# Attention with 32-bit scores in row tiles and each batch's finish spread over the next batch

## What was changed

Queries and keys are scaled in place as 32-bit numbers and turned as they are, four turns of 128 features for each tile of tokens. Eight heads share 128 partitions, two in each strip of 32. Keys are copied twice, each time with one head of a strip multiplied by zero (`mask`), so that a product over 32 rows gives the scores of one head; the four strips are four row tiles, and a group is the four heads of one hg in them. Rows of `w_o` are loaded in the order of heads that follows. Queries, keys and values have room for two batches. The finish of batch i-1 and the preparation of batch i+1 stand between the groups of batch i, on fixed group numbers; `OV`, `SQ` and `AT` lie in parts of `QKV` that are no longer needed. The sums use one PSUM bank (6), everything between groups another (7). The squares of the product rows and the copy of the turned tangents move from ScalarE to VectorE for all but the last batch (the squares for all). The removed lines (the functions of the stacks and the two `finish`/`attention` functions of each engine) are not shown again.

```diff
+        mask = sb("head_mask", [P, 2])
+        QT = sb("q_t", [P, 2, 2, S])
+        KT = sb("k_t", [P, 2, 2, 2, S])
+        VP = sb("v_ones", [P, 2, NT, H, 32])
         PR = sb("probs", [P, 4, 2, S])
...
+        def dead(i, n):
+            return QKV[:, i * NT:(i + 1) * NT, :, :].rearrange("p n h d -> p (n h d)")[:, n * NT * D:(n + 1) * NT * D]
+        def OV(i, j):
+            return dead(i, 0).rearrange("p (j h d) -> p j h d", j=NT, h=H)[:, j, :, :]
+        def SQ(i, j):
+            return dead(i, 1)[:, j * D:j * D + D]
+        def AT(i, j):
+            return dead(i, 2)[:, j * D:j * D + D]
+        def q_bank(i, j):
+            return j if i == 0 else 7
+        def k_bank(i, j):
+            return 4 + j if i == 0 else 7
+        def narrow_bank(i, j):
+            return (4 + j, 0) if i == B - 1 else (7, j % 2 * D)
+        def pair(i, j):
+            return i * NT + (j + 1 if i == B - 1 else j // 2 * 2 + 2)
+        def o_bank(i, j):
+            return j if i == B - 1 else 7
+        def head(hg, r):
+            return hg // 2 * 8 + 2 * r + hg % 2
...
+                rows = w_o.rearrange("(c r e d) n -> r e d c n", c=2, r=4, e=2)
+                for r in range(4):
+                    for e in range(2):
+                        sp.dma_start(Wo[e * 64 + r * HD:e * 64 + r * HD + HD, :, :], rows[r, e]).then_inc(loads, 16)
...
+                def turn_qk(i, j):
+                    pe.wait_ge(qk_scaled, i * NT + j + 1)
+                    if i and j:
+                        pe.wait_ge(q_copied, i * NT + j)
+                        pe.wait_ge(k_copied, i * NT + j)
+                    elif i > 1:
+                        pe.wait_ge(o_out, (i - 1) * NT)
+                    src = QKV[:, i * NT + j, :, :].rearrange("p h d -> p (h d)")
+                    for a in range(4):
+                        n = q_bank(i, j) if a < 2 else k_bank(i, j)
+                        mm = pe.transpose(bank(n, a * P, a * P + P), src[:, a * P:a * P + P], ident[:])
+                    mm.then_inc(qk_turned, 1)
+                def scores(g, half):
+                    i, hg, kt, m = g // 16, g // 4 % 4, g % 4, 2 * g + half
+                    if g % 16 == 0 and half == 0:
+                        pe.wait_ge(q_copied, (i + 1) * NT)
+                        pe.wait_ge(k_copied, (i + 1) * NT)
+                    if m >= 3:
+                        pe.wait_ge(probs_ready, m - 2)
+                    for r in (2 * half, 2 * half + 1):
+                        rows = slice(32 * r, 32 * r + 32)
+                        mm = pe.matmul(bank(2 * (m % 3) + r % 2), KT[rows, i % 2, hg % 2, hg // 2, kt * P:kt * P + P],
+                                       QT[rows, i % 2, hg // 2, :], start=True, stop=True)
+                    mm.then_inc(scores_mm, 1)
+                def weighted(g):
+                    i, hg, kt = g // 16, g // 4 % 4, g % 4
+                    pe.wait_ge(probs_ready, 2 * g + 2)
+                    if g % 16 == 0:
+                        pe.wait_ge(v_scaled, (i + 1) * NT)
+                    if kt == 0 and g:
+                        pe.wait_ge(o_copied, g // 4)
+                    for r in range(4):
+                        mm = pe.matmul(PS[32 * r:32 * r + 32, 6, :], VP[:, i % 2, kt, head(hg, r), :],
+                                       PR[:, (2 * g + r // 2) % 4, r % 2, :], start=(kt == 0), stop=(kt == 3),
+                                       skip_group_check=True)
+                    mm.then_inc(pv_mm, 1)
+                def turn_o(i, j):
                     pe.wait_ge(o_copied, i * 4 + 4)
+                    if i < B - 1:
+                        if j:
+                            pe.wait_ge(o_out, i * NT + j)
+                        elif i:
+                            pe.wait_ge(attn_out, i * NT)
+                    for hg in range(4):
+                        mm = pe.transpose(bank(o_bank(i, j), hg * P, hg * P + P), OT[:, hg, j * P:j * P + P], ident[:])
+                    mm.then_inc(o_turned, 1)
+                def turn_tangent(i, j):
+                    pe.wait_ge(attn_in, i * NT + j + 1)
+                    if i < B - 1:
                         if j >= 2:
+                            pe.wait_ge(attn_copied, i * NT + 2)
+                        elif i < B - 2:
+                            pe.wait_ge(q_copied, (i + 3) * NT)
+                            pe.wait_ge(k_copied, (i + 3) * NT)
+                        else:
+                            pe.wait_ge(o_out, (i + 1) * NT)
+                    n, a = narrow_bank(i, j)
+                    for k in range(2):
+                        mm = pe.transpose(bank(n, a + k * P, a + k * P + P), AT(i, j)[:, k * P:k * P + P], ident[:])
+                    mm.then_inc(attn_turned, 1)
+                def out_product(i, j):
+                    pe.wait_ge(attn_copied, i * NT + (j + 1 if i == B - 1 else NT))
+                    if i < B - 1 and j >= 2:
+                        pe.wait_ge(attn_out, i * NT + 2)
+                    n, a = (j, 0) if i == B - 1 else narrow_bank(i, j)
+                    for k in range(2):
+                        mm = pe.matmul(bank(n, a, a + D), UT[:, j, k, :], Wo[:, k, :], start=(k == 0), stop=(k == 1),
+                                       skip_group_check=True)
+                    mm.then_inc(attn_mm, 1)
+                def between(g):
+                    i, n = g // 16, g % 16
+                    if i and n < 4:
+                        turn_o(i - 1, n)
+                    if i + 1 < B and 4 <= n < 8:
+                        turn_qk(i + 1, n - 4)
+                    if i and n in (10, 11):
+                        for j in (2 * n - 20, 2 * n - 19):
+                            turn_tangent(i - 1, j)
+                    if i and n in (12, 13):
+                        for j in (2 * n - 24, 2 * n - 23):
+                            out_product(i - 1, j)
                 for j in range(NT):
+                    turn_qk(0, j)
+                for half in range(2):
+                    scores(0, half)
+                for g in range(G):
+                    if g + 1 < G:
+                        for half in range(2):
+                            scores(g + 1, half)
+                    between(g)
+                    weighted(g)
+                for j in range(NT):
+                    turn_o(B - 1, j)
+                for j in range(NT):
+                    turn_tangent(B - 1, j)
+                for j in range(NT):
+                    out_product(B - 1, j)
...
+                def square_o(i, j):
+                    act.wait_ge(o_out, i * NT + j + 1)
+                    act.activation(SQ(i, j), OV(i, j).rearrange("p h d -> p (h d)"), ACT.Square).then_inc(o_sq, 1)
+                for j in range(NT):
+                    act.wait_ge(qk_turned, j + 1)
+                    act.activation(QT[:, 0, :, j * P:j * P + P], bank(j, 0, D).rearrange("p (c t) -> p c t", c=2), ACT.Copy
+                                   ).then_inc(q_copied, 1)
+                for g in range(G):
+                    i, n = g // 16, g % 16
+                    for m in (2 * g, 2 * g + 1):
+                        act.wait_ge(scores_mm, m + 1)
+                        if g >= 2:
+                            act.wait_ge(pv_mm, g - 1)
                         act.activation(PR[:, m % 4, :, :], PS[:, 2 * (m % 3):2 * (m % 3) + 2, :], ACT.Exp,
                                        scale=1.0 / math.sqrt(HD)).then_inc(probs_ready, 1)
+                    if i and 1 <= n < 5:
+                        square_o(i - 1, n - 1)
+                    if i and n == 6:
+                        rsqrt(HR[:], SSH[:], LT[:])
+                    if i and n == 8:
+                        rsqrt(c(1), c(0), c(20))
                 for j in range(NT):
+                    square_o(B - 1, j)
+                rsqrt(HR[:], SSH[:], LT[:])
+                rsqrt(c(1), c(0), c(20))
+                for j in range(NT):
+                    act.wait_ge(attn_turned, (B - 1) * NT + j + 1)
+                    n, a = narrow_bank(B - 1, j)
+                    act.activation(UT[:, j, :, :].rearrange("p k t -> p (k t)"), bank(n, a, a + D), ACT.Copy).then_inc(attn_copied, 1)
...
+                def scale_qk(i, j):
+                    qk = QKV[:, i * NT + j, 0:2 * H, :]
+                    dve.tensor_tensor(qk, qk, HF[:, i * NT + j, 0:2 * H].unsqueeze(2).broadcast_to([P, 2 * H, HD]),
+                                      ALU.mult).then_inc(qk_scaled, 1)
                 def scale_v(i, j):
+                    dve.tensor_tensor(VP[:, i % 2, j, :, 0:HD], QKV[:, i * NT + j, 2 * H:3 * H, :],
+                                      HF[:, i * NT + j, 2 * H:3 * H].unsqueeze(2).broadcast_to([P, H, HD]), ALU.mult).then_inc(v_scaled, 1)
+                def copy_k(i, j):
+                    dve.wait_ge(qk_turned, i * NT + j + 1)
+                    n = k_bank(i, j)
+                    for e in range(2):
```

(288 more changed lines are left out.)

17 lines of the change are left out of this document (4 added, 13 removed).

## The computation

```python
q, k, v = (to_heads(plin(xm, w, b)) for w, b in ((w_q, b_q), (w_k, b_k), (w_v, b_v)))
qt, kt, vt = (logmap0(q), logmap0(k), logmap0(v))
scores = jnp.einsum('bhqd,bhkd->bhqk', qt, kt) / math.sqrt(HD)
attn = jax.nn.softmax(scores, axis=-1)
out_h = expmap0(jnp.einsum('bhqk,bhkd->bhqd', attn, vt))
attn_out = plin(from_heads(out_h), w_o, b_o)
attn_t = g_msa * logmap0(attn_out)
x = mobius_add(residual, expmap0(attn_t))
```

## The kernel as it stood

| | us |
|---|---|
| median of 3 runs | 2389.7 (2386.7 to 2391.3) |
| profiled execution, own time | 2387.7 |
| its span | 2385.9 |

### Its profile

How to read it: one execution, slowest core, us unless ns; L and a number is a source line. 1 busy time by engine, 2 the same in 40 slices (tenths; PEclk the granted TensorE clock), 3 DMA queues, 4 the chain that set the end, 5 groups by cost and what they waited for, 6 DMA issues and landing times. The chain is left out here.

```text
span 2385.9 us, 78089 instructions
## 1 busy us (share of the span) xinstructions
PE 2075.9 (87%) x32113; PEld 1689.0 (71%) x32129; DVE 1627.3 (68%) x8639; ACT 886.6 (37%) x3033; POOL 9.3 (0%) x6
## 2 busy tenths in 40 slices
PE   6627877259359999999999999999989999989998
PEld 2322333148339999999999999999877777768887
DVE  4475555654668888888888888888756555664665
ACT  1426666443532222222222222222212222255664
POOL 0000000100000000000000000000000000000000
PEclk8858988679755555555555555555569999999999
DMA  2000000100010000000000000000010000002230
GB/s 96 0 7 1 1 1 1 47 1 1 1 50 13 13 13 13 8 13 13 13 13 9 12 13 13 13 4 4 4 37 1 1 1 1 1 2 103 74 106 36
DMA packets 25485, 44.60 MB, mean 19 GB/s; under 512 B 4132, under 2 KB 17060, under 8 KB 24872
## 3 DMA queue, kind: packets, MB, share of 16 engines
q1 hardware_dynamic: 25128, 39.62, 5.0%
HBM read 37.52 MB, written 2.10 MB: 17 GB/s over the span
## 5 line engine op out<-in xcount | busy, mean ns | idle before, releaser
L1196 PE MATMUL gate_sums<-reset_parts,u_parts 128*128 128x4 f16 x6144 | 278.9, 170 | 2.7 <-DVE reset_parts L1378 0.9
L1196 PE MATMUL gate_sums<-fresh_parts,u_parts 128*128 128x4 f16 x6144 | 279.0, 170 | 2.3 <-DVE fresh_parts L1392 1.2
L1196 PEld LDWEIGHTS gate_sums<-fresh_parts,u_parts 128*128 128x128 f16 x6144 | 236.2, 106 | 48.8 <-DVE fresh_parts L1392 2.8
L1176 PE MATMUL gate_sums<-x_parts,w_x_parts 128*128 128x64 bf16 x2304 | 267.6, 230 | 0.0
L1196 PEld LDWEIGHTS gate_sums<-reset_parts,u_parts 128*128 128x128 f16 x6144 | 236.4, 106 | 27.7 <-DVE reset_parts L1378 4.7
L1253 ACT ACTIVATE r_gate<-gate_sums 128x8 f32<-128x8 f32 x512 | 90.6, 177 | 443.6 <-PE gate_sums L1196 443.6
L1196 PE MATMUL gate_sums<-state_parts,u_parts 128*128 128x4 f16 x6144 | 254.0, 168 | 0.0
L1196 PE MATMUL gate_sums<-kept_parts,u_parts 128*128 128x4 f16 x6144 | 246.6, 168 | 0.0
L1196 PEld LDWEIGHTS gate_sums<-state_parts,u_parts 128*128 128x128 f16 x6144 | 222.3, 105 | 0.0
L1196 PEld LDWEIGHTS gate_sums<-kept_parts,u_parts 128*128 128x128 f16 x6144 | 204.2, 105 | 19.4
L1258 ACT ACTIVATE candidate<-gate_sums 128x8 f32<-128x8 f32 x512 | 90.6, 177 | 214.3 <-PE gate_sums L1196 214.3
(11 more groups left out here) (425 smaller groups left out, 4233.6 us busy)
## 6 DMA issues: line engine op xcount, KB each, us to landing
e_weights_raw<-in_l SPq DMA_DIRECT2D x16, 1024.0 KB, 7.4
next_weights<-in_l SPq DMA_DIRECT2D x28, 256.0 KB, 2.7
x_tokens<-in_x SPq DMA_DIRECT2D x1, 2048.0 KB, 12.2
ff_out<-in_l SPq DMA_DIRECT2D x2, 1024.0 KB, 6.4
next_raw<-in_l SPq DMA_DIRECT2D x2, 1024.0 KB, 6.8
out_t<-xt SPq DMA_DIRECT2D x2, 1024.0 KB, 3.9
w_ada_sb<-in_l SPq DMA_DIRECT2D x1, 1536.0 KB, 6.8
w_qkv_sb<-in_l SPq DMA_DIRECT2D x1, 768.0 KB, 13.7
```

The costliest lines, as they stand in the source:

```text
L1176: pe.matmul(gate(half, g)[:, :, m, :], Wx[:, wp, k, w], XP[:, half, xp, k, :].rearrange("p (t b) -> p t b", b=B), start=False, stop=False, ...
L1196: mm = pe.matmul(out[:, m, :], U[:, u, k, w], parts[:, part, k, :], start=False, stop=last, skip_group_check=True)
```

## Expected

The prediction took TensorE's scores, weighted sums and pieces between groups, plus delayed copies, to bound the attention's stream. Savings of 68 us (stream) and 24 (start), less 1 (tail), sum to 91, giving 2298 us, range 2275 to 2345.

## Timing with the edit

The kernel now needs 3.7% less time.

| | us |
|---|---|
| median before, four runs | 2388.64 (2386.7 to 2391.3) |
| median after, four runs | 2299.77 (2299.0 to 2301.13) |
| ratio after / before | 0.9628, 95% interval 0.9611 to 0.9644 |
| span of the profiled execution | 2385.9 before, 2297.2 after |

What follows compares the result with a forecast made beforehand.

Steps and rivals of the forecast that it cites:

- Four row tiles run side by side: In the attention's score products: four row tiles overlap as the weighted sums' column tiles do, about 1.05 us a group.
- The stream of 173 us: Attention, first to last exponential: falls from 241 to about 173 us, a saving of 68.
- its first two terms: In the stream: 64 groups at 2.1 us, 134 us; turns and products between groups, 9 us in each of three batches, 27.
- The third: In the stream: VectorE, in order and nearly full, delays copies of sums by perhaps 4 us a batch, 12 us.
- Start and tail: Attention's ends: start shrinks from 38 to about 11 us, less 3 for later loads, saving 24; 25 us tail perhaps 1 longer.
- The other side: Attention's score products: row tiles do not overlap, 5.3 us a group, stream 378 us, time about 2505; no chance given.
- two tiles side by side instead of four: Attention's score products: only two row tiles overlap, 3.2 us a group, time about 2370; no chance given.

## Review

### Why the prediction was right

The forecast was 2298 us, faster; measured were 2299.8 against 2388.6. The main cause: 32-bit scores in four row tiles cost TensorE about as much as the stacked 16-bit ones did (1.07 us a group against 0.97, from their start to that of the next instruction), because the tiles run side by side. So the preparation of stacks could go, and the stream of exponentials, from the first to the last, closed up from 241 to 176 us while its start moved forward by 26.

*Four row tiles run side by side.* The prediction took this over from the column tiles of the weighted sums, where eight records passed in 1.06 us; no row before showed row tiles. The analogy held: the eight records of a group's scores take 1.07 us (1.24 in every second plain group) against a forecast of 1.05. With products over all 128 rows, nothing else changed, they took 3.63 us and the kernel 2439.7 us, slower than before the change: the whole gain hangs on the tiles. With the four products put into two of the four strips of 32 rows they took 1.91 us at full clock. The Trainium skill (TensorEngine Tiling (Array Packing), Theoretical Speedup) states up to 4x for a dimension of 32 or less; here it is 3.63 / 1.07 = 3.4.

*The stream of 173 us.* It was 176, and its first two terms came out as forecast: 64 groups at 2.15 us, 138 us against 134; the turns and products between groups 26 us against 27. The third, 12 us for copies of sums that VectorE delays, was a guess, and that the rest of the stream also comes to 12 us is luck. The waits for those copies are 6 us; slower products after the two longest of them (2.24 us each) make 3, and half clock in the first groups another 3, neither of which the forecast named. Its reason was half right: it called VectorE nearly full, but VectorE was busy for 73.5 of the 145 us from 185 to 330. What holds a copy up is its place behind a row of small column operations, and at the same place ScalarE waits 2.08 us for these columns before its next exponentials.

*Start and tail.* The first exponential comes 25.8 us earlier (forecast 24), the tail is 0.6 us longer (forecast 1). Sum of the measured parts: 65 + 25.8 - 0.6 = 90 us; the span fell by 88.7, since what follows the attention took 1.4 us longer.

*Which engine sets the pace now.* The prediction added TensorE's pieces one for one, that is, it took TensorE as the limit. With the scores in 16 bits, which shortens TensorE alone, the kernel took 2269.7 us, 30 less. So ScalarE, which had set the pace together with TensorE before, is no longer the limit: it waits 43 us for scores. In plain groups the two are still close: four exponentials take 4.01 of the 4.30 us of two groups.

*What the spread is worth.* With the finish of a batch put back in one piece the kernel took 2343.6 us. So 44 of the 89 us need the spread of the finish; the rest came with the row tiles and the shorter preparation, which stood between the groups in that run too. In pieces the finish of a batch cost the stream 7 to 10 us (6.7 of TensorE's work and, in two of three batches, 3.7 of a wait and the slow products after it), in one piece 23 to 25.

*The other side.* The forecast named row tiles that do not overlap, with 2505 us; the run without them gave 2439.7, since the eight records of the four score products pass at 0.45 us each (3.63 us), not the 4 x 1.06 us that the forecast had put. For two tiles side by side instead of four it named 2370; with two strips in use the kernel took 2379.5 us (2368.0 in the profiled execution). There the scores took less than the forecast's 2.12 us, but TensorE ran at half clock for some 35 us longer, so that this figure was near for another reason.

### What to carry to other kernels

Products with 32 rows can replace a stack of 16-bit parts at about the same cost if four of them are issued one behind the other, here in four strips and into four PSUM banks (other arrangements of banks were not tried); check that all four may start at once, and price the serial case, since it turns the gain into a loss. A chain of small steps between stretches of products costs its own length and the clock that TensorE loses while it waits, here 23 to 25 us a batch; cut into pieces between groups it cost 7 to 10 us, of which 6.7 were its work on TensorE. When pieces go in between, look at which engine was already full: here ScalarE and TensorE had tied, and every piece on TensorE was added in full.

### What the hardware showed beside this

The granted clock was worth as much as a term of the sum. With the four score products of a group put into two of the four strips, TensorE was busy without a gap from 160 to 200 us at a clock of 0.50 to 0.52, the lower of its two levels, and only then rose to 1.00, while the changed kernel, as busy, had 1.00 from 165 us on. The six executions of the kernel with two strips lay 17 us apart, those of the changed kernel 2 us, and the mean clock over the span fell from 0.715 to 0.709 as the time rose. What makes the difference is open. The Trainium skill (TensorEngine Tiling (Array Packing), Key Properties) says that changing the tiling mode drains TensorE; here it changes twice in each group, between score products and weighted sums, which go on 1.07 and 0.99 us after each other's start, and no run separates a cost of that.
